# Two-layer cross attention in fp32: the context transposed by way of DRAM and a VectorE block transpose instead of on TensorE

### What does this kernel compute?

```python
# layer 0
g_x = conv1x1(g_w, g_b, x_2).T;  theta_x = conv1x1(theta_w, theta_b, x).T;  phi_x = conv1x1(phi_w, phi_b, x_2)
W  = theta_x @ phi_x / 512
wy = conv1x1(w_w, w_b, (W @ g_x).T)
x1 = bn_gamma * (wy - bn_mean) * rsqrt(bn_var + EPS) + bn_beta + x
# layer 1
a = layer_norm(x_2, ln_gamma, ln_beta)
Q, K, V = x1 @ Wq.T, a @ Wk.T, a @ Wv.T              # 16 heads of 32
attn = softmax(where(mask, Q @ K.T * 32 ** -0.5, -inf))
out = x1 + tanh(gate) * ((attn @ V) @ Wo.T)
```

### What does the change do?

The normalised context is written to `xhat` (the space of `pg32`), stored to the DRAM tensor `xb`, loaded back in four pieces with 32-row groups interleaved into `a32`, and block-transposed by VectorE into the space of `cin`; ScalarE scales it from there into `a32`. The first sample keeps the TensorE transposes. ScalarE takes over the casts of phi and g and of the high maxima rows. The score products use four banks throughout. The first sample's set-up is reordered on all engines: some low parts change between GpSimd and VectorE, theta comes before the phi-g product, and warming transposes are distributed anew.

```diff
+        xhat = pg32[:, :, :].rearrange("p (k a) c -> p k (a c)", k=KC)
+        xhatT = cin[:, :, :].rearrange("p k n -> p (k n)").rearrange("p (d c) -> p d c", d=KN)
+        xb = nc.dram_tensor("xb", (C, N), F32, kind="Internal").ap()
-        SB = [(DB + ST)[n % 4] if n < 10 else ST[n % 2] for n in range(H)]
+        SB = [(DB + ST)[n % 4] for n in range(H)]
# SyncE; called after stack_q(nb, 1), before the maxima rows are moved
+            def shuffle(s, cb):
+                after_plain(sp, xhat_done, s, 2)
+                after_plain(sp, shuffled, s, -64)
+                sp.dma_start(xb.rearrange("(k p) n -> p k n", p=P), xhat).then_inc(xb_stored[0], 16)
+                after_plain(sp, xb_stored, s, 0)
+                after_plain(sp, aL_done, s, 0)
+                if cb is not None:
+                    after_plain(sp, oL_done, cb, 2)
+                for r in range(4):
+                    sp.dma_start(a32[DH * r:DH * r + DH, :, :].rearrange("j d (b i) -> j (d b i)", i=DH)
+                                 .rearrange("j (b n) -> j b n", n=P),
+                                 xb.rearrange("(b j) (r n) -> r j b n", j=DH, r=4)[r]).then_inc(shuffled[0], 16)
# GpSimd: rstd before the second low part of the attention output
+                    if pb is not None:
+                        make_rstd(pb)
                     out_low(1)
# ScalarE
+            def normalise_apart(s):
+                after(act, nmean_done, s, 1)
+                after(act, pgL_done, s, 0)
+                for k in range(KC):
+                    act.activation(xhat[:, k, :].rearrange("p (r d i) -> p r d i", r=4, d=KN),
+                                   cin[:, k, :].rearrange("p (d r i) -> p r d i", r=4, d=KN),
+                                   ACT.Identity, bias=nmean[:, k:k + 1]
+                                   ).then_inc(centred[0], 1)
+                after(act, rstd_done, s, 1)
+                for k in range(KC):
+                    after(act, centred, s, k + 1)
+                    act.activation(xhat[:, k, :], xhat[:, k, :], ACT.Identity, scale=rstd[:, k:k + 1]
+                                   ).then_inc(xhat_done[0], 1)
...
                 for j in range(4):
                     q_move(1, j)
+                if pb is not None:
+                    normalise_apart(pb)
...
                     x_high(pb)
-                    normalise(pb)
+                if projects:
+                    m_high(0)
+                if pb is not None:
+                    phi_g_cast(pb, 0)
                     a_transposed_out(pb, cb)
+                    phi_g_cast(pb, 1)
+                if projects:
+                    m_high(1)
+                if pb is not None:
+                    for i in range(2):
+                        a_high(pb, i)
                     theta_high(pb)
# VectorE
+            def transposed(s):
+                after(dve, cH_done, s, 1)
+                after(dve, cL_done, s, 1)
+                after(dve, shuffled, s, 0)
+                dve.transpose(xhatT, a32[:, :, :].rearrange("p d (b i) -> p (d b i)", i=DH)
+                              .rearrange("p (b d i) -> p d b i", d=KN, i=DH)).then_inc(xT_done[0], 1)
             def phi_g_out(s, i):
+                if not is_first(s):
+                    after(dve, xb_stored, s, 0)
                 after(dve, pg_full, s, i + 1)
...
                 if pb is not None:
                     phi_g_high(pb, 0)
+                    transposed(pb)
                 if projects:
                     maximum(13)
# TensorE, in the turn
-                    if pb is not None and n == 13:
-                        a_transposed(pb, nb)
# TensorE, the first turn
-                    m_product()
-                    keep_warm(4)
                     ww_transposed()
                     pe.wait_ge(small_low[0], 2)
                     theta(0)
+                    m_product()
+                    keep_warm(14)
+                    a_product()
+                    keep_warm(10)
+                    w_y()
                     keep_warm(6)
-                    a_product()
-                    keep_warm(8)
-                    w_y()
```

More of the change, by code:

```diff
@@ L172, in two_layer_cross_attention @@
         w_low = sem("w_low", 0)
-        wq_low = sem("wq_low", 0)
+        wk_low = sem("wk_low", 0)
         small_high = sem("small_high", 0)
@@ L179, in two_layer_cross_attention @@
         bias_stored = sem("bias_stored", 0)
+        xb_stored, shuffled, xT_done = sem("xb_stored", 16), sem("shuffled", 64), sem("xT_done", 1)
         HALF_IN = (2 * 5 + 1) * 16
@@ L228, in two_layer_cross_attention @@
         CUT = [sum(len(stage[m]) for m in range(n + 1)) for n in range(4)]
-        CUT_LOW = {n: CUT[n] - (n > 0) * len(stage[1]) for n in (0, 2, 3)}
+        CUT_LOW = {n: CUT[n] - CUT[0] for n in (1, 2, 3)}
         big = [(wk, wkT), (wq, wqT), (wv, wvT), (wo, woT)]
@@ L239, in load_c @@
             def load_c(s):
-                after_plain(sp, aT_full, s, 0)
+                after_plain(sp, a32_done, s, 0)
                 sp.dma_start(cin[:, :, :], ctx2[s].rearrange("(k p) n -> p k n", p=P)).then_inc(c_in[0], 16)
@@ L302, in _ @@
             sp.wait_ge(w_high[0], 1)
-            sp.wait_ge(w_low[0], CUT_LOW[0])
+            sp.wait_ge(wk_low[0], 2)
             load_weight(3)
@@ L324, in turn @@
                     stack_q(nb, 1)
+                    if pb is not None:
+                        shuffle(pb, cb)
                     for half in range(2):
@@ L377, in _ @@
             pool.tensor_tensor(bn_tmp[:, :], bn_scale[:, :], neg_half[:, :], ALU.pow).then_inc(setup_g[0], 1)
-            x_low(0)
             def phi_g_low(s):
@@ L408, in turn @@
                 if cb is None:
-                    cut_low(0)
+                    pool.wait_ge(mask_row_done[0], 1)
+                    cut_low(1)
                     cut_low(2)
@@ L423, in turn @@
                             out_low(0)
+                    if pb is not None:
+                        make_rstd(pb)
                     out_low(1)
                 if pb is not None:
-                    make_rstd(pb)
+                    if cb is None:
+                        make_rstd(pb)
                     c_low(pb)
@@ L465, in normalise, with phi_g_cast @@
                                    ).then_inc(xhat_done[0], 1)
+            def normalise_apart(s):
[11 more added lines that the diff above has]
+                                   ).then_inc(xhat_done[0], 1)
+            def phi_g_cast(s, i):
+                after(act, pg32_done, s, i + 1)
+                act.activation(gpv[:, 2 * i:2 * i + 2, :, 0, :],
+                               pg32[:, 2 * i:2 * i + 2, :].rearrange("p m (w c) -> p m w c", w=2), ACT.Copy
+                               ).then_inc(pgH_done[0], 1)
             def theta_high(s):
@@ L477, in a_transposed_out, with a_high @@
                 for d in range(KN):
-                    if d % 2 == 0:
+                    if is_first(s):
                         after(act, aT_full, s, d // 2 + 1)
-                    act.activation(a32[:, d, :], DB[d // 2][:, (d % 2) * C:(d % 2) * C + C], ACT.Identity,
+                        normal = DB[d // 2][:, (d % 2) * C:(d % 2) * C + C]
+                    else:
+                        after(act, xT_done, s, 0)
+                        normal = xhatT[:, d, :]
+                    act.activation(a32[:, d, :], normal, ACT.Identity,
                                    bias=vec[:, V_LB + d:V_LB + d + 1],
                                    scale=vec[:, V_LG + d:V_LG + d + 1]).then_inc(a32_done[0], 1)
[L483 to L487, removed]
+                    if is_first(s) and d % 2:
+                        a_high(s, d // 2)
+            def a_high(s, i):
+                after(act, a32_done, s, 2 * i + 2)
+                after(act, pg_full, s, 2)
+                act.activation(aT[:, 0, 2 * i:2 * i + 2, :], a32[:, 2 * i:2 * i + 2, :], ACT.Copy
+                               ).then_inc(aH_done[0], 1)
             def cut_high(n):
@@ L499, in _ @@
             normalise(0)
+            for i in range(2):
+                phi_g_cast(0, i)
             cut_high(0)
+            theta_high(0)
             a_transposed_out(0, None)
-            theta_high(0)
             def turn(cb, nb, pb):
@@ L551, in values, with m_high @@
                     act.activation(vt[:, i, :], CB[i][:, :], ACT.Copy).then_inc(V_done[0], 1)
+                def m_high(half):
+                    after(act, mT_full, nb, half + 1)
+                    after(act, mrow_in, nb, 32 * half)
+                    act.activation(mrow[:, 0, :], PV[0:H // 2, 0:C], ACT.Copy).then_inc(mH_done[0], 1)
                 projects, attends = nb is not None, cb is not None
@@ L573, in turn @@
                 if projects and not attends:
+                    for j in range(4):
+                        k_move(0, j)
                     k_high(1)
@@ L576, in turn @@
                     exp(k)
-                    if projects:
```

(46 more changed lines are left out.)

### What did one profiled run look like?

The page is one execution under the profiler, slowest core; times in us unless marked ns, Lnnn a source line. Parts: engine busy times, 40 slices in busy tenths (PEclk is TensorE's granted clock), DMA queues, the critical chain, the costliest instruction groups (busy, mean ns, idle before and its releaser), DMA issues.

```text
span 769.6 us, 17826 instructions
## 1 busy us (share of the span) xinstructions
PE 752.9 (98%) x6024; PEld 642.4 (83%) x6024; DVE 587.5 (76%) x1016; ACT 517.6 (67%) x870; POOL 355.6 (46%) x363
## 2 busy tenths in 40 slices
PE   6988999999999999999999999999999999999998
PEld 6877888888889888888888889888888888889875
DVE  7667777867878687777968778787787968787686
ACT  5576867667585766867667585776758677586733
POOL 4354455445445453455455445553444545445501
PEclk9999999999999999999999999999999999999999
DMA  8341513224141332413224142322513134150221
GB/s 272 93 114 41 127 57 87 54 69 123 56 110 49 94 79 69 123 56 89 49 74 118 56 123 61 85 63 69 123 56 96 43 88 105 63 130 30 58 56 56
DMA packets 33686, 64.73 MB, mean 84 GB/s; under 512 B 7410, under 2 KB 9090, under 8 KB 31618
## 3 DMA queue, kind: packets, MB, share of 16 engines
q1 hardware_dynamic: 33666, 64.46, 30.8%
HBM read 21.90 MB, written 8.40 MB: 39 GB/s over the span
## 4 chain that ended last, share of the span: by engine, by line
PE 91%; DVE 3%; DMA 2%; ACT 1%; SPq 1%; issue 1%; ACTq 0%; DVEq 0%
PE D L916 23%; PE C L916 22%; PE E L916 11%; PE ST L1079 8%; PE PV L1103 8%; PE ST L1042 5%; PE PV L1113 3%; PE D L1042 3%; PE PV L975 2%; PE C L1000 2%; PE D L925 2%; DMA qst<-qst 1%; SPq L255 1%; PE PV L1056 1%; ACT kst L541 1%
## 5 line engine op out<-in xcount | busy, mean ns | idle before, releaser
L420 POOL TENSOR_TENSOR pts<-pt 128x256 f32<-128x256 f32 x240 | 174.9, 742 | 216.8 <-ACT pt L515 142.6
L515 ACT ACTIVATE pt<-ST 128x512 f32<-128x512 f32 x248 | 138.9, 587 | 106.4 <-PE ST L1079 106.4
L753 DVE RECIPROCAL rec<-PV 128x256 f32<-128x256 f32 x62 | 109.0, 1758 | 26.1 <-PE PV L1113 22.2
L809 DVE TENSOR_REDUCE nmx<-ST 128x2 f32<-128x512 f32 x160 | 106.7, 683 | 11.6 <-PE ST L1042 10.4
L916 PE MATMUL C<-wv,cs 128*128 128x512 f32 x384 | 109.3, 396 | 0.0
L916 PE MATMUL D<-cs,wk 128*128 128x256 f32 x768 | 101.1, 281 | 0.0
L916 PE MATMUL D<-xs,wq 128*128 128x256 f32 x768 | 100.7, 281 | 0.0
L916 PE MATMUL E<-wo,os_ 128*128 128x512 f32 x360 | 99.7, 399 | 0.1
L1079 PE MATMUL ST<-qst,kst 99*128 99x256 f32 x496 | 96.5, 292 | 0.0
L916 PEld LDWEIGHTS D<-cs,wk 128*128 128x128 f32 x768 | 95.0, 188 | 0.2
L916 PEld LDWEIGHTS D<-xs,wq 128*128 128x128 f32 x768 | 94.9, 188 | 0.0
(11 more groups left out here) (123 smaller groups left out, 1219.2 us busy)
## 6 DMA issues: line engine op xcount, KB each, us to landing
cin<-ctx SPq DMA_DIRECT2D x16, 512.0 KB, 3.7
xin<-x SPq DMA_DIRECT2D x16, 512.0 KB, 4.5
kst<-ks SPq DMA_DIRECT2D x128, 64.0 KB
kst<-kst SPq DMA_DIRECT2D x32, 256.0 KB
qst<-gp SPq DMA_DIRECT2D x128, 64.0 KB
qst<-qst SPq DMA_DIRECT2D x32, 256.0 KB
out<-res SPq DMA_DIRECT2D x15, 512.0 KB, 3.0
pt<-wkT SPq DMA_DIRECT2D x1, 1024.0 KB, 8.0
```

Source lines behind the costliest of these rows:

```text
L420: pool.tensor_tensor(pts[:, k % 4, :], pt[:, k % 8, 0:C], pt[:, k % 8, C:2 * C], ALU.add).then_inc(pts_done[0], 1)
L515: act.activation(pt[:, k % 8, :], TB[k % len(TB)][:, :], ACT.Exp, scale=SCALE).then_inc(exp_done[0], 1)
L753: dve.reciprocal(rec[:, :], src[:, C:2 * C]).then_inc(rec_done[0], 1)
L809: dve.tensor_reduce(nmx[:, :, n], SB[n][:, :].rearrange("p (a s) -> p a s", a=2), AX.X, ALU.max, negate=True).then_inc(max_done[0], 1)
```

### What were the times without the change?

| what | before |
|---|---|
| time, median of 3 runs | 771.5 us (771.19 to 772.34) |
| the profiled execution's own time | 771.48 us |
| its span | 769.6 us |
| PE busy | 752.9 us (98%) |
| DVE busy | 587.5 us (76%) |
| ACT busy | 517.6 us (67%) |
| POOL busy | 355.6 us (46%) |
| chain that ended last | PE 91%, DVE 3%, DMA 2% |
| granted TensorE clock, mean | 0.995 |

### Did it help?

New time over old: 1.0093, so slower.

The kernel went from 771.92 us (median of 4 runs, one more than above) to 779.66 us (median of 4 runs, 777.68 to 780.14): a ratio of 1.0093, with a 95% interval of 1.0071 to 1.0116. It is slower by about 7.7 us. The profiled execution took 780.14 us, its span is 778.3 us, 8.7 more than before.

The account below looks back on a forecast made before the run. TensorE, without idle time in a steady turn of about 45.9 us, was taken as the bound; 14 longer turns add 20 us, less 4 us at the start: about 787 us. Predicted 786 us, range 758 to 804.

Parts of the forecast that it names:

- Work taken from TensorE counts in full, and any new wait does too.: TensorE, steady turn: no idle time, so eight context transposes saved give at most 1.04 us per sample; new waits count.
- The 3.43 us wait for the scaling of ww goes; about 4 us at the start.: Start: the weight transpose's 3.43 us wait goes as GpSimd's subtraction moves away; with the new order, 4 us gained.
- The round trip lands near 379, 10.3 us after the query moves.: DRAM store and load of the context: query moves end 368.68, normalised 371.4, stored about 374.8, loaded near 379.
- The block transpose costs VectorE about 1.28 us.: VectorE's transpose of 1,024 columns after the load: about the 1.28 us of two subtractions, ending at 380.4.
- A turn becomes 1.4 us longer; 14 turns give 20 us.: Phi-g product: could start near 386 instead of 384.85; a turn some 1.4 us longer, 20 us in 14 turns.
- The tail: After the block transpose: ScalarE's scaling, casts, maxima copy and high halves to 384.8, VectorE's last pieces to about 386.
- The strongest way to the other side: the tail hides behind TensorE, near 754 us.: Rival: round trip two or three microseconds earlier, ScalarE tail hidden, near 754 us; chance of faster by over 0.2% 0.27.

### Why was the prediction right, and what was mis-sized?

The prediction said slower, 786 us in a range of 758 to 804; 779.66 us was measured. The main cause of the loss is that the way of the context by DRAM and through VectorE's block transpose makes the end of each turn late. TensorE is spared 0.88 us of transposes per turn, but in the turn that was read it starts the phi-g product 1.09 us later behind the last score products, because the last row of VectorE's list is not ready, and the transposes of the second maxima 0.31 us later; the mean turn goes from 45.90 to 46.73 us. Put together from runs that share the new order of the first sample: without the way by DRAM and without the casts on ScalarE 765.67 us, with a turn of 45.86; with the way by DRAM alone 778.50, with a turn of 46.37; with both, which is the change, 779.66, with a turn of 46.73. So 0.51 us per turn come with the way by DRAM and 0.36 with the casts on top of it. What goes in together with the way by DRAM (four banks for the score products, normalising earlier, the high halves at the end of ScalarE's list) was not taken apart further. The totals hide the second, because with the casts on VectorE one of them, 4.14 us long beside a GpSimd instruction, makes the start 2.7 us later. The new start on its own gives 5.9 us, the rest of the change takes 14.0 back.

**"Work taken from TensorE counts in full, and any new wait does too."** Right. TensorE had no idle time in a turn, and the eight transposes were worth 0.88 us there by the chain of waits (I had allowed 1.04 at most). With one swap in VectorE's list, the low maxima row ahead of the low halves of the context, the wait of 0.93 us went, the mean turn fell to 45.93 us and the kernel took 768.47 us, 11.2 less.

**"The 3.43 us wait for the scaling of ww goes; about 4 us at the start."** Right in mechanism, too small in size: the scaling went from 4.83 to 0.48 us, the first product of the loop came 4.7 us earlier, and the new start alone was worth 5.9 us. How much of that the other parts of the new order gave was not taken apart.

**"The round trip lands near 379, 10.3 us after the query moves."** Nearly so: in the turn that I read the moves ended at 370.93 and the transpose began at 380.90, 9.97 us later; store and load land 2.8 us after issue each. But I let the whole chain hang on the transfers. With the load set free of the store, the kernel took 774.79 us and the turn became only 0.27 us shorter. At 380.80 VectorE finished phi, which stands ahead of the transpose, so an earlier landing could win 0.1 us in this turn; over the whole run the transpose waited for the load in 9 of 15 samples, 3.2 us in all. The chain of waits puts 13% of the span, some 100 us, on DMA because it follows the last of two releases that come close together; it is no price for the transfers. The Trainium skill fits a DMA's time in "DMA: Bandwidth & Descriptors", § Anatomy of one DMA, as 2.0 us and the bytes over 436 GB/s; an estimate from that page for 512 KB is 3.2 us, for another issue path than the one here, and the store's 2.8 us agrees roughly.

**"The block transpose costs VectorE about 1.28 us."** Right, 1.25. Cutting it to 0.45 us shortened the turn by 0.54 and brought 772.3 us, no faster than before the change. So more than half of the 0.83 us that a turn lost hangs on its length. The order of the last operations alone accounts for 0.80 (46.73 to 45.93 with the swap). The two are no parts that add up: both shorten the same chain.

**"A turn becomes 1.4 us longer; 14 turns give 20 us."** This is the step that was mis-sized. The tail was as foreseen, with the low maxima row as its last piece, and from the end of the block transpose to the phi-g product it took the 5.6 us that I had reckoned (ScalarE's pieces measured 2.08, 0.61, 0.37 and 1.13 us, where I had 2.04, 0.6, 0.4 and 1.3); but a turn grew by 0.83 us only. The transpose ended 11.2 us after the query moves, where I had 11.7, of which 0.4 was a slip at the store (371.4 and 3.0 make 374.4, not 374.8). And I had taken 1.4 us where the sum, 386 against 384.85, gave 1.15. Thirteen turns gave 10.8 us, and the turn right behind the start, which I had not set apart, lost 3.0: 13.8 us in the place of 20.

**"The strongest way to the other side: the tail hides behind TensorE, near 754 us."** Not reached even where the wait was gone. With the low maxima row made first, the turn took 45.93 us, as before the change, although 0.88 us of transposes were still spared. In a turn of that kernel the transposes of the second maxima start 0.38 us later behind the products ahead of them than before the change (1.78 and 1.40 us), and the product with the phi-g matrix 0.37 us later behind the score products (0.85 and 0.48): 0.75 of the 0.88. What would be left if the round trip were shortened as well was not tried.

**The casts.** The prediction counted them in ScalarE's tail. With the way by DRAM they cost 0.36 us in a turn, though the totals are close: 778.50 us with the casts back on VectorE against 779.66. With TensorE's transposes the kernel with the casts on ScalarE took 25 us more (790.86 against 765.67; the two also differ in the place of the high halves and of GpSimd's rstd), because there the first high maxima row stands behind 2.6 us of normalising on ScalarE and VectorE idles 1.71 us for it. That the two parts depend on each other so much I had not seen.

### What carries over to other kernels?

Taking work off the engine that is always busy gains only as long as the replacement's last result comes before that engine arrives: add up the new chain to the last operation of the last engine's list, and ask which single operation the busy engine then waits for. Here that operation was 0.41 us long and stood last for no need; one swap was worth 11.2 us, nearly as much as all the transposes that TensorE was spared (15 x 0.88 = 13.2). When a change has several parts, time them apart: a start that gained 5.9 us hid in a change that lost 7.7. And read the turns and the start of each run apart: with the casts back on VectorE the turns won 4.7 us and the start lost 2.7, of which the total showed 1.2.

### What did the runs show of the hardware that was not expected?

- VectorE's block transpose of fp32 took 1.25 us for 1,024 columns and 0.45 us for 256 on 128 partitions. The Trainium skill says in "VectorE: DVE Perf Modes", § The three transpose paths, that it transposes 32 x 32 blocks only; the load in four pieces, which puts the blocks in place, agrees with that.
- Eight fp32 transposes on a busy TensorE took 0.88 us in the chain, 0.11 each, though the profile lists 0.27 us for one: pipelined, they cost less than their rows say.
- A VectorE cast that takes 0.43 us otherwise took 4.14 us beside a GpSimd instruction of 4.56 us, and ended 0.28 us after it (54.81 and 54.53), like the second scaling of the ww weights in the kernel before, which took 4.63 us beside a GpSimd instruction of 4.53 and 0.29 alone.
- Behind two waits near the start the granted clock was lower, and the products took longer. In the changed kernel TensorE waited 1.37 and 0.82 us at 55 to 58 us, and the phi-g product then took 2.08 us instead of 1.22, the key tile 2.25 instead of 1.57, 1.5 us together. The windows there show a mean granted clock (the third column from the end) between the two levels, 1.2 and 2.4 GHz:

```profile
56.00:60.00 4.00, 3.03 (x16) 2.81 (x17) 2.65 (x6) 3.36 (x7) 2.49 (x4) 0.72 0.14 21
60.00:64.00 4.00, 4.00 (x31) 4.00 (x31) 1.90 (x6) 1.09 (x2) 1.62 (x3) 0.85 0.32 118
```

In the kernel before, waits of 1.39 and 0.57 us at the same place (61 to 63 us) left it at 1.00 in both windows from 60 to 68 us; what makes the difference the runs do not show. The turn behind the start, 3.0 us longer than before the change, so divides: 1.3 us for its phi-g product and first key tile (3.96 and 2.64 us to the next score products), 1.8 for the second maxima (3.17 and 1.39 us), 1.1 for the low maxima row, less 0.9 of transposes and 0.3 elsewhere.
